# Second expert layer with its activations as the stationary operand

**Profile.** One profiled execution on the slowest core, in us unless ns is written; L12 is line 12 of the kernel. 1 busy time (PEld: TensorE's weight loads), 2 busy tenths in 40 slices (PEclk: granted clock), 3 DMA queues, 4 the chain that ended last, 5 costly groups with the idle time before them and its releaser, 6 DMA issues.

```text
span 804.6 us, 12823 instructions; the slowest of 8 cores (802.0 to 804.6 us)
## 1 busy us (share of the span) xinstructions
PE 781.0 (97%) x5316; PEld 486.4 (60%) x5316; DVE 607.1 (75%) x686; ACT 449.9 (56%) x617; POOL 223.3 (28%) x117
## 2 busy tenths in 40 slices
PE   7999999999999999999988989999999999999997
PEld 4644444444444444457456656555688888888885
DVE  4877787776887998978599888666786866685662
ACT  3211211125465888634589746554786776686763
POOL 0000000000999999941057602310800000000000
PEclk9999999999999999999999999999999999999999
DMA  6623233220375535432840001001636367447710
GB/s 182 226 104 105 105 104 104 98 95 19 107 234 172 182 124 202 157 137 104 185 131 2 2 1 53 1 1 53 209 105 190 115 220 260 141 146 240 218 46 14
DMA packets 18201, 98.51 MB, mean 122 GB/s; under 512 B 2400, under 2 KB 2912, under 8 KB 7776
## 3 DMA queue, kind: packets, MB, share of 16 engines
q1 hardware_dynamic: 18144, 97.69, 36.6%
HBM read 93.23 MB, written 0.26 MB: 116 GB/s over the span
## 4 chain that ended last, share of the span: by engine, by line
PE 86%; DVE 6%; ACT 4%; issue 2%; DMA 1%; SPq 1%; DVEq 0%; ACTq 0%
PE psum L1394 27%; PE psum L1396 27%; PE psum L1395 27%; ACT A L705 2%; DMA raw<-in_ctx_stream 1%; SPq L486 1%; PE psum L1598 1%; DVE A L1117 1%; PE psum L1795 1%; PE psum L1673 1%; PE psum L1409 1%; PE psum L1424 1%; DVE S L918 0%; PE psum L1799 0%; DVE A L1197 0%
## 5 line engine op out<-in xcount | busy, mean ns | idle before, releaser
L569 ACT ACTIVATE whi<-raw 128x2048 f16<-128x2048 f32 x51 | 97.2, 1906 | 185.6 <-PE psum L1396 156.7
L525 POOL TENSOR_TENSOR run_sum<-run_sum,S 128x512 f32<-128x512 f32 x64 | 142.5, 2227 | 204.7 <-DVE A L1017 198.8
L888 DVE SCALAR_TENSOR_TENSOR wlo<-raw,whi 128x2048 f16<-128x2048 f32 x50 | 120.6, 2412 | 43.8 <-ACT whi L569 43.7
L1394 PE MATMUL psum<-whi,A 128*128 128x512 f16 x272 | 103.1, 379 | 0.8 <-DVE A L918 0.7
L1394 PE MATMUL psum<-A,whi 128*128 128x512 f16 (+1 forms) x272 | 100.5, 370 | 3.5 <-DVE wlo L927 3.5
L1396 PE MATMUL psum<-whi,A 128*128 128x512 f16 x272 | 103.1, 379 | 0.0
L1395 PE MATMUL psum<-wlo,A 128*128 128x512 f16 x272 | 103.1, 379 | 0.0
L1395 PE MATMUL psum<-A,whi 128*128 128x512 f16 (+1 forms) x272 | 100.5, 369 | 0.0
L1396 PE MATMUL psum<-A,wlo 128*128 128x512 f16 (+1 forms) x272 | 100.4, 369 | 0.0
L1394 PE MATMUL psum<-S,whi 128*128 128x256 f16 (+1 forms) x304 | 84.6, 278 | 0.3 <-DVE S L918 0.3
L1395 PE MATMUL psum<-S,whi 128*128 128x256 f16 (+1 forms) x304 | 84.6, 278 | 0.0
(11 more groups left out here) (198 smaller groups left out, 1535.4 us busy)
## 6 DMA issues: line engine op xcount, KB each, us to landing
raw<-in_ctx_stream SPq DMA_DIRECT2D x31, 1024.0 KB, 5.1
raw<-in_first_stream SPq DMA_DIRECT2D x16, 1024.0 KB, 11.5
A<-in_first_stream SPq DMA_DIRECT2D x16, 1024.0 KB, 15.9
S<-in_second_stream SPq DMA_DIRECT2D x8, 1024.0 KB, 6.9
raw<-in_square_stream SPq DMA_DIRECT2D x5, 1024.0 KB, 5.0
S<-in_slot_embeds SPq DMA_DIRECT2D x4, 1024.0 KB, 9.0
S<-in_slot_turned SPq DMA_DIRECT2D x4, 1024.0 KB, 8.4
S<-A SPq DMA_DIRECT2D x32, 128.0 KB, 2.3
```

The costliest lines, as they stand in the source:

```text
L525: nc.gpsimd.tensor_tensor(run_sum[:, :], run_sum[:, :], S[:, tile, :], ALU.add).then_inc(sum_kept, 1)
L569: nc.scalar.activation(flat(w[u][0]), raw[u], ACT.Copy, scale=1.0 if n == N_WQ else UP).then_inc(ahead_hi if n == AHEAD else split_hi, 1)
L888: nc.vector.scalar_tensor_tensor(flat(w[u][1]), raw[u], UP, flat(w[u][0]), ALU.mult, ALU.subtract).then_inc(ahead_lo if n == AHEAD else sp ...
L1394: nc.tensor.matmul(out_, lhs[0], rhs[0], start=start, stop=False)
```

**Starting point.**

| what | value |
| --- | --- |
| time, median of 3 runs | 807.11 us (806.54 to 807.95) |
| the profiled execution's own time | 806.77 us |
| its span on the slowest core (core 5) | 804.6 us |
| TensorE busy over the span | 781.0 us (97%) |
| TensorE busy, 616 to 644 us (about one expert) | 28.00 of 28.00 us, granted clock 1.00 |
| starts of two 256-column fp16 matmuls of the last second layer | 797.41 and 797.52 us |
| 30 matmuls of 32 columns, each with a weight load, head output | starts from 440.52 to 441.25 us |
| chain of waits: a pair of transposes of the expert result | 0.22 us, at 643.30 us and once for each expert |
| copy x2_own (128x512 f32 from PSUM) | 681 ns, once |
| VectorE idle before 584.24 us | 4.88 us, released by ScalarE's high part of the first activations |
| VectorE, b2_cols times 32 (128x8) | 0.54 us at 578.82 us |

**Computes.**

```python
def _L0_ffn_ref(x, norm_gamma, slot_norm_gamma, slot_embeds, w1, b1, w2, b2):
    E, S, DIM, HID = 8, 256, 512, 2048            # per core: 512 tokens, 128 own columns of DIM
    ...
    slots = jnp.einsum('bnd,bnes->besd', xn, dispatch)
    h = jnp.einsum('besd,edh->besh', slots, w1) + b1[None, :, None, :]
    h = jax.nn.gelu(h, approximate=False)
    eo = jnp.einsum('besh,ehd->besd', h, w2) + b2[None, :, None, :]
    eo = eo.reshape(b, e * s, DIM)
    out = jnp.einsum('bmd,bnm->bnd', eo, combine)
```

**Change tried.** In the second layer the activations are now the stationary operand (two halves of 128 slots) and the weights the moving one (128 columns), so each chunk takes 24 matmuls of 128 columns. The two halves go to banks 4 and 5, for every expert the same two. The result has slots on partitions, and the transposes and their step are gone. The bias varies along the free axis, so it is loaded as rows broadcast to all partitions, scaled by 32 in two VectorE instructions, and added while the result leaves PSUM. The sums of the token weights move from bank 4 to bank 6. Bank 5 is now needed at the first second-layer product, so x2_own is copied in iteration 0 of VectorE's loop rather than in iteration 2, behind the low part of chunk 2.

```diff
@@ -179,9 +179,9 @@
         slot_bias = sb("slot_bias", [P, ST], F32)
         slot_sum, slot_rec = sq_sum, sq_root
         b1_cols = sb("b1_cols", [P, E * HT], F32)
-        b2_cols = sb("b2_cols", [P, E], F32)
-
-
+
+
+        b2_rows = [rows_2[:, 1, :], cst[:, C_DECAY:C_DECAY + QT * P]]
         ident = cst[:, C_ID:C_ID + P]
         ones = cst[:, C_ONE:C_ONE + P]
         decay = cst[:, C_DECAY:C_DECAY + QT * P]
@@ -242,7 +242,7 @@
         second_16 = [[view(S, at + 2 * i, 2, F16, HT, OWN) for i in range(2)] for at in (60, 56)]
         hid = [view(S, 2 * u, 2, F32, CT, ES) for u in range(2)]
         hid_16 = [[view(S, 40 + 2 * u + i, 1, F16, CT, ES) for i in range(2)] for u in range(2)]
-        eo = [view(S, 44, 1, F32, 2, ES)[:, u, :] for u in range(2)]
+        eo = [view(S, 44, 1, F32, 2, 2, OWN)[:, u, :, :] for u in range(2)]
         eo_16 = [view(S, 45, 1, F16, 4, ES)[:, i, :].rearrange("p (a n) -> p a n", a=2) for i in range(2)]
         x2_own = run_sum
         rec_rows = qneg
@@ -352,6 +352,7 @@
         own_copied = sem("own_copied")
         b1_loaded = sem("b1_loaded")
         b2_loaded = sem("b2_loaded")
+        b2_scaled = sem("b2_scaled")
         second_loaded = sem("second_loaded")
         second_hi = sem("second_hi")
         second_lo = sem("second_lo")
@@ -360,7 +361,6 @@
         hid_lo = sem("hid_lo")
         second_mm = sem("second_mm")
         eo_kept = sem("eo_kept")
-        eo_turned = sem("eo_turned")
         eo_hi = sem("eo_hi")
         eo_lo = sem("eo_lo")
         comb_mm = sem("comb_mm")
@@ -435,7 +435,6 @@
             sp.dma_start(cst[:, C_ONE:C_KPOS + KT], consts[0][:, C_ONE:C_KPOS + KT]).then_inc(lens_loaded, 16)
             load(1)
             sp.dma_start(b1_cols[:, :], b1).then_inc(b1_loaded, 16)
-            sp.dma_start(b2_cols[:, :], b2).then_inc(b2_loaded, 16)
 
             sp.wait_ge(masks_ready, 1)
             sp.dma_start(cst[:, C_SET:C_END], consts[1][:, C_SET:C_END]).then_inc(decay_loaded, 16)
@@ -498,6 +497,8 @@
 
             sp.wait_ge(xn_lo, QT)
             load_second(0)
+            for i in range(2):
+                sp.dma_start(b2_rows[i], b2[i, :].partition_broadcast(P)).then_inc(b2_loaded, 16)
             for i in range(2, E * HC):
                 if i in (2, 3):
 
@@ -851,12 +852,11 @@
                     nc.scalar.activation(hid_16[i % 2][0], hid[i % 2], ACT.Copy, scale=UP).then_inc(hid_hi, 1)
 
             def out_high(e):
-                act.wait_ge(eo_turned, e + 1)
+                act.wait_ge(eo_kept, e + 1)
                 if e:
 
                     act.wait_ge(comb_mm, e)
-                nc.scalar.activation(eo_16[0], psum[:, 6, 0:2 * P].rearrange("p (a n) -> p a n", a=2),
-                                     ACT.Copy).then_inc(eo_hi, 1)
+                nc.scalar.activation(eo_16[0], eo[e % 2], ACT.Copy).then_inc(eo_hi, 1)
 
             nc.scalar.activation(table[:, 2:3], exp_up[:, 0:1], ACT.Gelu)
             act.wait_ge(b1_loaded, 16)
@@ -1339,18 +1339,20 @@
                     dve.wait_ge(sums_step, 5)
                 if e >= 2:
 
-                    dve.wait_ge(eo_turned, e - 1)
-                nc.vector.tensor_scalar(eo[e % 2], psum[:, 4 + e % 2, 0:ES], 1.0 / UP, b2_cols[:, e:e + 1],
-                                        ALU.mult, ALU.add).then_inc(eo_kept, 1)
+                    dve.wait_ge(eo_lo, e - 1)
+                bias = b2_rows[e // 4][:, e % 4 * OWN:(e % 4 + 1) * OWN].unsqueeze(1).broadcast_to([P, 2, OWN])
+                nc.vector.scalar_tensor_tensor(eo[e % 2], psum[:, 4:6, 0:OWN],
+                                               1.0 / UP, bias, ALU.mult, ALU.add).then_inc(eo_kept, 1)
 
             def out_low(e):
                 dve.wait_ge(eo_hi, e + 1)
-                nc.vector.tensor_tensor(eo_16[1], psum[:, 6, 0:2 * P].rearrange("p (a n) -> p a n", a=2), eo_16[0],
-                                        ALU.subtract).then_inc(eo_lo, 1)
-
-
-            dve.wait_ge(b2_loaded, 16)
-            link(nc.vector.tensor_scalar(b2_cols[:, :], b2_cols[:, :], UP, None, ALU.mult))
+                nc.vector.tensor_tensor(eo_16[1], eo[e % 2], eo_16[0], ALU.subtract).then_inc(eo_lo, 1)
+
+
+            dve.wait_ge(b2_loaded, 32)
+            for rows in b2_rows:
+                nc.vector.tensor_scalar(rows, rows, UP, None, ALU.mult).then_inc(b2_scaled, 1)
+            dve.wait_ge(b2_scaled, 2)
             for i in range(E * HC):
                 e, hc = divmod(i, HC)
                 hidden_low(i)
@@ -1360,7 +1362,7 @@
                     out_low(e - 1)
                 for n in chunks_ahead(i):
                     lo_part(n)
-                if i == 2:
+                if i == 0:
                     dve.wait_ge(own_turned, 1)
                     nc.vector.tensor_copy(x2_own[:, :], psum[:, 5, :]).then_inc(own_copied, 1)
                 if i in LOW_AT:
@@ -1369,7 +1371,7 @@
                     h = i - SUMS_AT
                     cols = slice(ES * h, ES * (h + 1))
                     dve.wait_ge(rec_mm, 1)
-                    nc.vector.reciprocal(rec_rows[:, cols], psum[:, 4, cols]).then_inc(rec_ready, 1)
+                    nc.vector.reciprocal(rec_rows[:, cols], psum[:, 6, cols]).then_inc(rec_ready, 1)
                 if hc == HC - 1 and e + 1 < E:
                     second_low(e + 1)
             keep_out(E - 1)
@@ -1763,28 +1765,20 @@
                     pe.wait_ge(slot_lo, 4 * MC)
                 pe.wait_ge(second_lo, e + 1)
                 pe.wait_ge(hid_lo, i + 1)
-                if e == 1 and hc == 0:
+                if i == 0:
                     pe.wait_ge(own_copied, 1)
-                if e >= 2:
-                    pe.wait_ge(eo_kept, e - 1)
-                if e == 2 and hc == 0:
-                    pe.wait_ge(rec_ready, 2)
+                if e:
+                    pe.wait_ge(eo_kept, e)
                 for k in range(CT):
                     if i == E * HC - 1 and k == 2:
 
                         pe.wait_ge(hid_lo, i + 2)
-                    last = product(psum[:, 4 + e % 2, 0:ES], [x_[:, CT * hc + k, :] for x_ in second_16[e % 2]],
-                                   [x_[:, k, :] for x_ in hid_16[i % 2]],
-                                   hc == 0 and k == 0, hc == HC - 1 and k == CT - 1)
+                    for m in range(2):
+                        slots = slice(m * P, (m + 1) * P)
+                        last = product(psum[:, 4 + m, 0:OWN], [x_[:, k, slots] for x_ in hid_16[i % 2]],
+                                       [x_[:, CT * hc + k, :] for x_ in second_16[e % 2]],
+                                       hc == 0 and k == 0, hc == HC - 1 and k == CT - 1)
                 last.then_inc(second_mm, 1)
-
-            def turn_out(e):
-                pe.wait_ge(eo_kept, e + 1)
-                if e:
-                    pe.wait_ge(eo_lo, e)
-                for m in range(2):
-                    last = nc.tensor.transpose(psum[:, 6, m * P:(m + 1) * P], eo[e % 2][:, m * P:(m + 1) * P], ident)
-                last.then_inc(eo_turned, 1)
 
             def combine(e):
 
@@ -1807,16 +1801,12 @@
                 first_products(i)
                 if i == SUMS_AT:
                     pe.wait_ge(sums_step, ST - 1)
-                    pe.wait_ge(eo_kept, 1)
-                    nc.tensor.matmul(psum[:, 4, :], ones, token_sums[:, :], start=True, stop=True).then_inc(rec_mm, 1)
+                    nc.tensor.matmul(psum[:, 6, :], ones, token_sums[:, :], start=True, stop=True).then_inc(rec_mm, 1)
                 if i:
                     second_products(i - 1)
-                if hc == 1 and e:
-                    turn_out(e - 1)
                 if hc == (2 if e < E - 1 else HC - 1) and e:
                     combine(e - 1)
             second_products(E * HC - 1)
-            turn_out(E - 1)
             combine(E - 1)
 
 
@@ -1878,7 +1868,7 @@
             "slot_embeds": np.ascontiguousarray(a["L0_ffn_slot_embeds"].reshape(M, D)[:, turn]),
             "slot_turned": np.stack([cut(a["L0_ffn_slot_embeds"].reshape(M, D)[512 * i:512 * (i + 1), turn].T, 512)
                                      for i in range(MC)]),
-            "b1": b1, "b2": np.ascontiguousarray(a["L0_ffn_b2"][:, own].T), "consts": consts,
+            "b1": b1, "b2": a["L0_ffn_b2"][:, own].reshape(2, -1), "consts": consts,
         })
     in_maps = []
     for core in range(CORES):
```

**Forecast.** TensorE was taken to bound the expert stage, busy for all of 28.00 us between 616 and 644 us. Terms -2.0 + 1.9 + 0.8 = +0.7 us, with some room for shorter matmuls, gave 807.9 us, range 806.0 to 810.2.

**Effect.** The edit hardly moved the run time (+0.21%).

The changed kernel took 808.53 us (median of 14 runs) against 807.19 us before: a ratio of 1.0021, 95% interval 1.0012 to 1.0029, so about 1.7 us slower (1.0 to 2.3). The profiled execution took 808.56 us. In some executions, of the kernel before too, the cores of one die ran at a lower clock (one took 949.78 us); the ratios, counts and means of cores leave these out, which is why the second experiment rests on 4 of its 8.

The account below looks back on a forecast made before the run.

Parts of the forecast that it names:

- What leaves TensorE's stream: Expert stage: seven pairs of transposes leave, 1.5 us, and the last result's pass through TensorE, 0.5 us; sum -2.0 us.
- Matmuls of 128 columns instead of 256: Second layer: 24 matmuls replace 12 per chunk, about 2 ns per added start, +0.8 us over 32 chunks, perhaps up to 2.
- The case feared most: Second layer: weight loads stop hiding behind shorter matmuls, 60 ns each instead of 55, about 4 us more, 811.5 us.
- Both together: Expert stage without the copy's wait: -2.0 us leaving TensorE's stream, +0.8 us for shorter matmuls; 806.0 us forecast.
- Scaling the bias rows and using the same two banks for every expert: Expert stage: scaling falls into VectorE's idle 4.88 us; single banks cost nothing, results leaving during the next 5 us.
- The wait for the copy: Chunk 0's second-layer products wait for x2_own until 588.9 us, so chunk 2's first layer starts at 590.3, not 588.37: +1.9 us.
- Within 0.2%: Whole kernel: most likely no difference beyond 0.2% from the kernel before; chance of "same" 0.69.

Follow-up runs that it names:

- the second experiment: Kernel before, with x2_own copied in iteration 0 behind the low part of chunk 2 and the first second-layer product waiting for it; ratio 1.0040.

**Why the prediction was right, and where it was too small.**

The main cause of the slowdown is one wait. TensorE's first second-layer product needs PSUM bank 5 free, and the copy that frees it stood behind the low part of a weight chunk. With only that copy moved to where VectorE was idle, the changed kernel took 0.9985 (0.9975 to 0.9995) of the kernel before's time, where with the copy in its place it took 1.0019 on the same chip; the wait alone, put into the kernel before, cost 1.0040 (1.0026 to 1.0053).

Point by point:

- **What leaves TensorE's stream**, forecast as seven pairs of transposes, 1.5 us, and a step of 0.5 us at the end. Right: the end went from 1.54 to 1.02 us, and the transposes are gone from the period of an expert.
- **Matmuls of 128 columns instead of 256**, forecast at 0.055 us from start to start and +0.8 us in all. Right: in the changed kernel a core at the full clock ran 24 of them in 1.34 us, 0.056 us each, weight load included. The case feared most, 60 ns a matmul, did not come (its forecast of 811.5 us is also slightly off by its own numbers: 768 x 5 ns on top of 807.9 us is 811.7). An expert's period fell by 0.09 us where the pair of transposes alone is 0.22, so the 48 more matmuls of an expert take back 0.13 us, 1.0 us for eight experts. The Trainium skill ("TensorE: Matmul & The Clock Gate", Back-to-back issue gap) has about 81 ns for a matmul of 128 columns in a stream with weight loads, and 56 ns for one by itself. By the first figure the change would have been far slower; the trace disagrees with it and agrees with the second.
- **Both together**, -2.0 + 0.8 = -1.2 us, is what the changed kernel with only the copy moved shows: 0.9985 of 807.35 us, the median of the kernel before on the same chip, is 1.2 us less (0.4 to 2.0), and the mean core is 1.02 us faster.
- **Scaling the bias rows and using the same two banks for every expert**, forecast as free. Right: VectorE was still idle for 3.21 us after the scaling, and on the slowest core TensorE has no further wait from 588.80 us, when the second layer starts, until its last weighted sum at 801.51 us.
- **The wait for the copy**, forecast at +1.9 us: the first second-layer products, which also wait for the copy of the residual's columns out of bank 5 (x2_own), start at 588.9 us, take 1.3 us and so delay the rest. This is the term that was mis-sized. Its own length was right: 2.62 us in place of 0.66 is +1.96. The step that failed is that the products behind it "take 1.3 us": that took the full clock for granted. On three cores of eight in one execution and six of eight in another, TensorE's granted clock fell to half (1.2 GHz) behind the wait; on the slowest of them the 24 products took 2.51 us instead of 1.34 and the next three matmuls 0.64 instead of 0.33, about 1.5 us more. Averaged over cores, wait and clock cost 805.12 - 802.40 = 2.72 us (the changed kernel against the same with only the copy moved), not 1.9. With matmuls that nobody reads put into the wait, no core's clock fell there and 0.60 us of the 2.72 came back; the other 2.12 are about the wait's length. The 0.60 is less than 1.5 because not every core falls, and some fall at other waits, in the kernel before too: 45 of 64 cores had a mean clock of 0.998 or less with the wait idle, 24 of 88 with it filled. That is 0.43 of the cores more, at 1.5 us each an estimated 0.65 us.

The forecast, a sum of +0.7 us and a time of 807.9 us, was therefore low; +1.7 us and 808.5 us were measured, inside the range of 806.0 to 810.2 us. "Within 0.2%", the likeliest case as forecast, was missed by a hair or not at all: the ratio is 1.0021, with an interval (1.0012 to 1.0029) on both sides of 1.002.

**What to carry to other kernels.**

When a change makes an engine need a buffer earlier, move what frees the buffer by its own readiness and not by one loop iteration: here the operand was ready long before, 3.21 us of idle VectorE lay ahead of it, and its place in the queue turned a gain of 0.15% into a loss of 0.2%. Count a wait of TensorE not only by its length but also by what the clock does behind it, and look at it on every core: with one and the same wait three cores of eight lost the clock in one execution and six in another. In this stream bound by TensorE, half the moving columns with twice the stationary tiles cost only 2 to 3 ns per added matmul (0.13 us for 48), so here the orientation could be chosen by what saves a transpose.

**What the hardware showed that was not expected.**

- After 2.6 us without a matmul TensorE's granted clock fell to half on 13 of 24 cores (3 of 8 and 6 of 8 of the changed kernel, 4 of 8 of the kernel before with the wait alone), though on the slowest core it had been busy without a gap for the 10 us before. At this place of the kernel before, and of the changed kernel with the copy moved, the wait on the slowest core is 0.6 to 0.7 us, and none of their 16 cores fell. Falls stand behind other waits too: one of 1.98 us at 397 us in the changed kernel, one of 3.46 us at 14 us in the kernel before. The fall came after the restart, not in the wait: on core 6 of the changed kernel the first two matmuls behind the new wait were still 0.06 us apart, on core 1 the first 18 were at the full rate (0.95 us), and cores of one program, with the same wait, differed. The Trainium skill ("TensorE: Matmul & The Clock Gate", Part 1: The HAM clock gate) has the same two levels and says that activity releases the throttle and idleness brings it back; the trace agrees: the clock fell behind the idle wait of 2.6 us, and on none of eight cores with that wait filled.
- At half clock matmuls of 128 columns start 0.107 us apart (22 steps from 588.86 to 591.21 us on core 6), at full clock 0.0557 us (23 steps from 588.11 to 589.39 us on core 0): a little less than twice. The same page (section "Wait — 56ns, not 53.3ns?") has a fixed cost of about 2.5 ns that shows at the full clock alone; 0.0557 us is 128 columns at 2.4 GHz plus 2.3 ns, and 0.107 is 128 columns at 1.2 GHz with nothing added, so the trace agrees.
